# Keys permuted in their eviction, softmax scaling behind the next maximum, and 16 instead of 25 weight blocks cast ahead, in an eight-core transformer layer

## The chip, the cores and the metric

One Trainium2 chip, all 8 cores. Each core computes two of the 16 sequences with a full copy of the weights; the cores do not talk to each other. The time is that of the slowest core, in device microseconds. TensorE (PE), VectorE (DVE), ScalarE (ACT), GpSimd (POOL) and SyncE (SP) run their own instruction streams and wait for each other on semaphores. GpSimd and SyncE issue DMAs here: GpSimd those that turn float32 into bf16, SyncE all others.

## The reference

One layer, post-norm, float32 in and out, on x of 16 x 2048 x 1024:

```python
q, k, v = x @ wq_w.T + wq_b, x @ wk_w.T + wk_b, x @ wv_w.T + wv_b    # 16 heads of 64
A = softmax(einsum('bhik,bhjk->bhij', q, k) / 8)
x = layernorm(x + (A @ v) @ wo_w.T + wo_b)
h = silu((x @ w1.T) * w1_s) * ((x @ w2.T) * w2_s)                    # 1024 -> 4096
h = gelu((h @ h1.T) * h1_s); h = gelu((h @ h2.T) * h2_s)             # 4096 -> 4096, erf form
x = layernorm(x + (h @ w3.T) * w3_s)                                 # 4096 -> 1024
```

## The kernel before

**Stages.** A core first projects its two sequences (96 groups of 8 matmuls each), then runs eight panels (`p`, 0 to 7) of 512 tokens: output projection and first norm, the two gated matrices (W12, 64 groups of 8 matmuls), two hidden layers (H1, H2, 32 groups of 32 matmuls each) and W3 (8 groups of 32). A group `g` fills one of three PSUM banks `pF`; `peF` counts groups done, `evA` and `evV` their evictions by ACT and DVE. Between the groups stand the attention units, 512 in all: unit `u` is one head and 128 queries. Its scores (4 matmuls) fill `pS`, of which there is one; DVE takes the negated maximum `nm` (L830), ACT the exponential into one of three buffers `Eb` with the row sum (L757), DVE the reciprocal, the scaling and a transpose (L837, L839, L842), and SP moves the result to `ET` by four DMAs (L483, semaphore `sT0` to `sT2`). After eight units a values matmul (L676) reads `ET` and `Vt`. Units 0 to 63 lie in the projection, 24 positions apart.

**Order.** Every engine's stream is merged by `interleave` from several generators, each of which yields a position ahead of its instructions; the smallest position goes next. One matmul is one position, so `p_proj(g)` is 8g and `p_unit(u)` is 112 + 24u for the first 64 units. A number behind a position (`p_unit(u) + 22`) therefore says behind what else of the same engine an instruction is queued. Within its stream each engine is strictly in order.

**Projection.** `XT` holds a sequence transposed, in bf16, [128 features, 8 chunks k, 2048 tokens]. For a pair of heads `oc` there are 4 groups of Q (`w` = 0) and 4 of K (`w` = 1), one for each quarter `t4` (`g_qk`, `pe_qk`, L551). Q reads 512 neighbouring tokens. K is wanted in another order of tokens (pairs of tokens, dealt out over four blocks, as the DVE transposes in 32 x 32 blocks of pairs need it), and gets it by reading `XT` with a step: `XTk` takes 2 of every 8 tokens, so each K group needs all four quarters. ACT adds the bias and writes `stQK[0]` (L718) or `stQK[1]` (L721), SP stores them to `qTd` and `kTd`. V goes through DVE (L810) to `stV`, four buffers, and by SP to `vTd`. Units load `Kt`, `Qt`, `Vt` from there. `XT` of sequence 0 is cast straight from `xT` by GpSimd; that of sequence 1 is cast early to a bf16 copy `xT1b` in HBM (L359) and loaded by SP after the last group of sequence 0 (L381).

**Weights.** `wall` holds 90 blocks of 2 MB in float32: 16 of W12, 32 of H1, 32 of H2, 2 of Wo, 8 of W3. `wab` is a bf16 copy in HBM, 1 MB a block, which this launch makes. The ring `W` has 4 slots of one block; load `q` goes to slot q % 4 once the group that last used the slot is done. In panel 0 a block comes in one of two ways. A block of `AHEAD` (25: every fourth, and the last four of W3) was cast from `wall` to `wab` during the projection, in halves of 512 KB (L365), half i after the transfer of unit i, and SP loads it (L417). Any other is cast from `wall` straight into its slot by GpSimd (`cast_load`, L333), and SP stores the slot to `wab` (L430, `sp_stores`); the next load of that slot waits for the store as well. All panels after it load from `wab` only. The first two casts, of Wo, go into the ring early.

GpSimd's whole stream is one list in program order: loads of the first sequence, the two Wo blocks, `xT1b`, the 50 halves, the remaining 63 casts.

Of the kernel before, what the change touches and what calls it, by code (L numbers as in the profile page):

```python
# [26 lines left out]
AHEAD = sorted([b for b in range(B_WO) if b % 4 == 3] + [B_W3 + 3] + [B_W3 + 4 + i for i in range(4)])  # L27
# [10 lines left out]
def g_qk(s, oc, w, t4):  # L38
    return s * 96 + (24 * oc if oc < 2 else 32 + 8 * oc) + w * 4 + t4
# [59 lines left out]
def evacuations():  # L99
# [13 lines left out]
    for s in range(SEQ):  # L113
        for half in range(2):
            for jj in range(KC):
                dve(g_v(s, jj, half))
        for oc in range(DC):
            for w in range(2):
                for t4 in range(4):
                    act(g_qk(s, oc, w, t4))  # L120
# [69 lines left out]
def by_cast(b, p):  # L190

    return p == 0 and b not in AHEAD


def ring_values():

    landed, stored, kept = {}, {}, {}
    nc_, np_, ns_ = [0] * 4, [0] * 4, [0] * 4
    for q, b, p, _, _ in ring_loads():
        i = q % 4  # L200
        again = p == 0 and b in (B_WO, B_WO + 1) and b in kept
        if by_cast(b, p) and not again:
            nc_[i] += 16
            ns_[i] += 16
            landed[q], stored[q], kept[b] = (f"sWc{i}", nc_[i]), ns_[i], q
        else:
            np_[i] += 16
            landed[q] = (f"sW{i}", np_[i])
    return landed, stored, kept
# [14 lines left out]
def build():  # L224
# [14 lines left out]
    xT1b = dt("xT1b", [4, DC, 128, 512], BF16, kind="Internal").ap()  # L239
# [49 lines left out]
    names = ["small", "sWV0", "sWV1", "sX1", "peF", "peS", "peAV", "evA", "evV", "tanh", "dvM", "actE", "dvS",  # L289
# [8 lines left out]
    landed, stored, kept = ring_values()  # L298
# [23 lines left out]
    XTk = XT[:, :].rearrange("p (k t i c e) -> p k c t i e", k=DC, t=8, i=32, c=4, e=2)  # L322
# [14 lines left out]
    def _(g):  # L337
# [17 lines left out]
        ring = [(q, b, last) for q, b, p, last, _ in ring_loads() if q in stored]  # L355
        for q, b, last in ring[:2]:
            cast_load(g, q, b, last)
        for t4 in range(4):
# [12 lines left out]
    def sp_project(sy):  # L371
# [3 lines left out]
        for s in range(SEQ):  # L375
            if s == 1:
                yield p_proj(96)
                sy.wait_ge(H["sX1"], 64)
                sy.wait_ge(H["peF"], g_qk(0, DC - 1, 1, 3) + 1)
                for t4 in range(4):  # L380
                    sy.dma_start(out=XTq[:, t4],  # L381
                                 in_=xT1b[t4].rearrange("a p f -> p a f")).then_inc(H[f"sXU{t4}"], 16)
# [21 lines left out]
    def sp_weights(sy):  # L404
        for q, b, p, last, pos in ring_loads():
            if q in stored:
# [8 lines left out]
            elif p == 1 and b in kept or b >= B_WO and b in kept and p == 0:  # L415
                sy.wait_ge(H[f"sWs{kept[b] % 4}"], stored[kept[b]])
            sy.dma_start(out=W[:, (q % 4) * 4096:(q % 4 + 1) * 4096], in_=wab[b]).then_inc(H[f"sW{q % 4}"], 16)  # L417

    def sp_stores(sy):
        for b, q in sorted(kept.items(), key=lambda e: e[1]):  # L420
            if q < 4:
                yield p_proj(80) + q
            elif b < B_H1:
                yield p_panel(0) + 32 * b + 2
            elif b < B_WO:
                yield p_panel(0) + 512 + 32 * (b - B_H1) + 2
            else:
                yield p_w3(0) + 8 * (b - B_W3) + 2
# [110 lines left out]
    def pe_qk(t, s, oc):  # L539
        for w in range(2):  # L540
            for t4 in range(4):
                g = g_qk(s, oc, w, t4)
                yield p_proj(g)
                if s == 0 and w == 0 and t4 == 0:
                    t.wait_ge(H[f"sWQK{oc}"], 16)
                if oc == 0 and w == 0:
                    t.wait_ge(H[f"sX{'TU'[s]}{t4}"], 16)
                free_bank(t, g)
                for k in range(DC):
# [433 lines left out]
```

## Time and profile before

| | us |
|---|---|
| median of 3 runs | 6621.76 |
| lowest and highest | 6617.81, 6960.03 |
| profiled execution, its own time | 6631.47 |
| its span, slowest core (7) | 6629.5 |
| spans of the other cores | 6593.6 to 6618.3 |
| PE busy in the span | 6130.7 (92%) |
| DVE, ACT, POOL busy | 3036.3, 2149.2, 109.0 |

Durations are read from one profiled execution on its slowest core. A stretch is given in us from the span's start. "Busy" counts the time in which at least one instruction of the engine runs; for PE the ends of matmuls are modelled, so what it waited for tells more than the share. The DMA share is the mean over 16 DMA engines of the time that packets took and can pass 1 where packets of two queues overlap. In windows the busy times stand in the order PE, PEld (weight loads), DVE, ACT, POOL. Queue 0 carries what GpSimd issues, queue 1 what SyncE issues.

### The profile page before, as it was taken

How to read it: one execution, taken by the hardware profiler on the slowest of the kernel's cores; microseconds unless marked ns; L12 is line 12 of the kernel's file. 1: busy time of each engine (PE TensorE's matmuls, PEld its weight loads, DVE VectorE, ACT ScalarE, POOL GpSimd, SP SyncE). 2: the span in 40 equal slices, each digit the busy share in tenths (PEclk: the TensorE clock that was granted, in tenths of full speed). 3: DMA queues.
4: the chain of work that ended last, by engine and by line, in shares of the span. 5: the costliest groups of instructions: out<-in, count | busy, mean ns of one | idle time of the engine just before them, and what ended most of it. 6: DMA issues, size and time to landing. Idle time of an engine off the chain costs nothing.

```text
span 6629.5 us, 78067 instructions; the slowest of 8 cores (6593.6 to 6629.5 us)
## 1 busy us (share of the span) xinstructions
PE 6130.7 (92%) x28672; PEld 2540.6 (38%) x28672; DVE 3036.3 (46%) x3236; ACT 2149.2 (32%) x2416; POOL 109.0 (2%) x137
## 2 busy tenths in 40 slices
PE   5989688888999999998999999998999899999999
PEld 1222233333344334443344334443444334444444
DVE  1545653335644474446544574437544564443001
ACT  1333333332344334442334234432344234421000
POOL 1000000000000000000000000000000000000000
PEclk8989799999999999999999999999999999999999
DMA  9898599998666666666666666666666766664443
GB/s 154 180 190 174 149 257 253 250 254 253 190 201 202 223 195 197 206 201 217 194 201 199 225 188 199 201 202 217 189 205 201 225 191 198 205 218 152 153 165 139
DMA packets 635973, 1328.07 MB, mean 200 GB/s; under 512 B 90320, under 2 KB 495952, under 8 KB 543440
## 3 DMA queue, kind: packets, MB, share of 16 engines
q1 hardware_dynamic: 526976, 1214.02, 58.4%
q0 software_dynamic: 108624, 109.06, 12.0%
q8 instruction: 236, 3.87, 0.2%
q14 instruction: 137, 1.12, 0.1%
HBM read 1028.20 MB, written 157.29 MB: 179 GB/s over the span
## 4 chain that ended last, share of the span: by engine, by line
PE 74%; DMA 10%; DVE 7%; issue 5%; SPq 2%; ACT 2%; DVEq 0%; POOL 0%; ACTq 0%; POOLq 0%
PE pF L605 48%; PE pF L588 10%; PE pF L551 5%; DMA W<-wall 4%; PE pA L676 4%; PE pF L630 4%; PE pS L660 3%; DVE nm L830 3%; DMA vTd<-stV 2%; DMA ET<-Eb 1%; DVE Eb L839 1%; SPq L483 1%; PE pF L644 1%; DMA W<-wab 1%; DVE th L817 1%
## 5 line engine op out<-in xcount | busy, mean ns | idle before, releaser
L605 PE MATMUL pF<-Hb,W 128*128 128x512 bf16 x16384 | 3622.9, 381 | 83.7 <-DMA W<-wall 83.5
L605 PEld LDWEIGHTS pF<-Hb,W 128*128 128x128 bf16 x16384 | 1577.0, 98 | 2104.3 <-issue 272.2
L830 DVE TENSOR_REDUCE nm<-pS 128x1 f32<-128x2048 f32 x512 | 1166.8, 2279 | 1490.6 <-PE pS L660 1490.6
L757 ACT ACTIVATE Eb<-pS,nm 128x2048 bf16<-128x2048 f32 x512 | 1007.0, 1967 | 2158.6 <-DVE nm L830 2156.3
L588 PE MATMUL pF<-yT,W 128*128 128x512 bf16 x4096 | 930.6, 380 | 80.3 <-DVE th L817 66.0
L746 ACT ACTIVATE Hb<-pF,cc 128x512 bf16<-128x512 f32 x512 | 342.4, 686 | 1327.5 <-PE pF L605 1325.7
L842 DVE STREAM_TRANSPOSE Eb<-Eb 128x1024 f32<-128x1024 f32 x512 | 637.6, 1245 | 54.0
L588 PEld LDWEIGHTS pF<-yT,W 128*128 128x128 bf16 x4096 | 378.5, 96 | 625.0 <-issue 168.8
L690 ACT ACT_TABLE_LOAD x368 | 472.1, 1283 | 6.4
L837 DVE RECIPROCAL rz<-zs 128x1 f32<-128x1 f32 x512 | 82.7, 161 | 852.9 <-ACT Eb L757 850.6
L551 PE MATMUL pF<-XT,wqk_sb 128*128 128x512 bf16 x1024 | 371.5, 528 | 82.9 <-DMA XT<-xT 33.0
L839 DVE TENSOR_SCALAR Eb<-Eb,rz 128x2048 bf16<-128x2048 bf16 x512 | 386.4, 755 | 56.6 <-DVE rz L837 2.8
L660 PE MATMUL pS<-Kt,Qt 64*128 64x512 bf16 x2048 | 316.8, 388 | 69.2 <-ACT Eb L757 55.2
L737 ACT ACTIVATE th<-pF,sh 128x512 f32<-128x512 f32 x256 | 175.4, 685 | 489.0 <-PE pF L588 473.1
L630 PE MATMUL pF<-W,Hb 128*128 128x512 bf16 x1024 | 241.6, 396 | 65.3 <-DMA W<-wab 48.7
L676 PE MATMUL pA<-ET,Vt 128*64 128x512 bf16 x2048 | 253.3, 400 | 43.0 <-DMA ET<-Eb 43.0
L900 DVE TENSOR_TENSOR th<-pF,s3b_sb 128x512 f32<-128x512 f32 x64 | 43.5, 679 | 523.2 <-PE pF L630 518.3
L817 DVE SCALAR_TENSOR_TENSOR th<-th,pF 128x512 f32<-128x512 f32 x256 | 173.6, 678 | 179.4 <-ACT th L737 179.4
L551 PEld LDWEIGHTS pF<-XT,wqk_sb 128*128 128x128 bf16 x1024 | 108.1, 110 | 331.9 <-issue 288.3
L630 PE MATMUL pF<-Hb 128*128 128x512 bf16 x1024 | 225.4, 379 | 0.0
L823 DVE SCALAR_TENSOR_TENSOR Hb<-pF,s12h,th 128x512 bf16<-128x512 f32 x256 | 191.1, 746 | 60.5 <-PE pF L588 33.9
L676 PEld LDWEIGHTS pA<-ET,Vt 128*64 128x64 bf16 x2048 | 120.4, 112 | 173.3 <-issue 88.2
(39 smaller groups left out, 1339.0 us busy)
## 6 DMA issues: line engine op xcount, KB each, us to landing
W<-wab SPq DMA_DIRECT2D x623, 1024.0 KB, 5.7
ET<-Eb SPq DMA_DIRECT2D x2048, 128.0 KB, 3.2
W<-wall POOLq DMA_DIRECT2D x65, 1024.0 KB, 20.3
wab<-W SPq DMA_DIRECT2D x65, 1024.0 KB, 11.8
Kt<-kTd SPq DMA_DIRECT2D x128, 256.0 KB, 6.6
Vt<-vTd SPq DMA_DIRECT2D x64, 512.0 KB, 4.1
Hb<-wab SPq DMA_DIRECT2D x32, 1024.0 KB, 12.6
wab<-wall POOLq DMA_DIRECT2D x50, 512.0 KB, 9.8
```

What stands on the lines that cost most here:

```text
L551: ins = t.matmul(pF[g % 3][:, :], wqk_sb[:, o:o + 128], XTq[:, t4, k] if w == 0 else XTk[:, k, t4], start=(k == 0), stop=(k == DC - 1))
L588: ins = t.matmul(pF[g % 3][:, :], W[:, o:o + 128], yTv[:, :, k // 2, :, k % 2], start=(k == 0), stop=(k == DC - 1))
L605: ins = t.matmul(pF[g % 3][:, :], W[:, (q % 4) * 4096 + k * 128:(q % 4) * 4096 + (k + 1) * 128], src[:, k * 512:(k + 1) * 512], start=(k = ...
L630: ins = t.matmul(pF[g % 3][:, :], Hb0[:, k * 512 + qt * 128:k * 512 + (qt + 1) * 128], rhs, start=(k == 0), stop=(k == HC - 1))
L660: ins = t.matmul(pS[:, (half * 2 + c) * 512:(half * 2 + c + 1) * 512], Qt[hpg % 2][o:o + 64, h2 * 512 + qt * 128:h2 * 512 + (qt + 1) * 128 ...
L676: ins = t.matmul(pA[h2 * 64:h2 * 64 + 64, :], Vt[:, j * 128 + h2 * 64:j * 128 + h2 * 64 + 64], ETv[h2][:, :, j // 2, :, j % 2], start=(j = ...
L690: sc.preload_act_table_set(name)
L746: sc.activation(dst[:, c * 512:(c + 1) * 512], pF[g % 3][:, :], AF.Gelu, scale=hs_[:, layer * HC + c:layer * HC + c + 1]).then_inc(H["evA" ...
L757: sc.activation(Eb[u % 3][:, :], pS[:, :], AF.Exp, bias=nm[:, u % 4:u % 4 + 1], accum_out=zs[:, u % 4:u % 4 + 1]).then_inc(H["actE"], 1)
L830: v.tensor_reduce(nm[:, u % 4:u % 4 + 1], pS[:, :], axis=AX.X, op=ALU.max, negate=True).then_inc(H["dvM"], 1)
L839: a = own(v.tensor_single_scalar(Eb[u % 3][:, :], Eb[u % 3][:, :], rz[:, u % 4:u % 4 + 1], ALU.mult))
L842: v.transpose(pairs, pairs).then_inc(H["dvS"], 1)
```

## The change

- **Keys.** K groups read `XTq` like Q groups. The permutation of tokens is made in ACT's eviction instead: it reads the bank in order and writes pairs of elements to `stK`, a view of `stQK[1]` with four blocks of 512 elements.
- **The turn.** Since a K group now needs one quarter only, the groups of the last head pair of sequence 0 and of the first of sequence 1 go quarter by quarter, Q then K (`qk_order`). `xT1b` is gone. GpSimd casts each quarter of sequence 1 straight into `XT` as soon as its last K group is done; these four DMAs stand between halves 23 and 24 of the casts ahead.
- **Casts ahead.** 16 blocks instead of 25: every seventh of the ring's 84, and the last four of W3. Half i waits for the transfer of unit i + 2 instead of unit i. So 72 blocks instead of 63 are cast into the ring and stored (the two of Wo beside them as before); `PATTERN` allows stores in later panels but holds only 0.
- **Scaling.** `dve_scale` for the first 64 units stands at `p_unit(u) + 26`, behind the maximum of the next unit at `p_unit(u) + 25`.

```diff
-AHEAD = sorted([b for b in range(B_WO) if b % 4 == 3] + [B_W3 + 3] + [B_W3 + 4 + i for i in range(4)])
+RING = list(range(B_WO)) + list(range(B_W3, B_W3 + 4))
+AHEAD = [b for i, b in enumerate(RING) if i % 7 == 6] + [B_W3 + 4 + i for i in range(4)]
+PATTERN = [0]
+STORED_IN = {b: PATTERN[i % len(PATTERN)] for i, b in enumerate(b for b in RING if b not in AHEAD)}
...
 def g_qk(s, oc, w, t4):
-    return s * 96 + (24 * oc if oc < 2 else 32 + 8 * oc) + w * 4 + t4
+    turn = (s, oc) in ((0, DC - 1), (1, 0))
+    return s * 96 + (24 * oc if oc < 2 else 32 + 8 * oc) + (t4 * 2 + w if turn else w * 4 + t4)
+def qk_order(s, oc):
+    return sorted(((w, t4) for w in range(2) for t4 in range(4)), key=lambda e: g_qk(s, oc, *e))
...
-    XTk = XT[:, :].rearrange("p (k t i c e) -> p k c t i e", k=DC, t=8, i=32, c=4, e=2)
+    stK = stQK[1][:, :].rearrange("p (c r e) -> p r c e", c=4, r=256, e=2)
...
-        for t4 in range(4):
-            g.dma_start(out=xT1b[t4].rearrange("a p f -> p a f"),
-                        in_=xT[1, t4].rearrange("a p f -> p a f")).then_inc(H["sX1"], 16)
         hr = 2048 // RUN
-        for u in range(2 * len(AHEAD)):
-            b, h = AHEAD[u // 2], u % 2
+        for i in range(2 * len(AHEAD)):
+            b, h, u = AHEAD[i // 2], i % 2, i + 2
+            if i == 24:
+                for t4 in range(4):
+                    g.wait_ge(H["peF"], g_qk(0, DC - 1, 1, t4) + 1)
+                    g.dma_start(out=XTq[:, t4], in_=xT[1, t4].rearrange("a p f -> p a f")).then_inc(H[f"sXU{t4}"], 16)
             g.wait_ge(H[f"sT{u % 3}"], 64 * (u // 3 + 1))
...
-                                   XTq[:, t4, k] if w == 0 else XTk[:, k, t4],
+                ins = t.matmul(pF[g % 3][:, :], wqk_sb[:, o:o + 128], XTq[:, t4, k],
...
-                            ins = sc.activation(stQK[1][:, t4 * 512:(t4 + 1) * 512], pF[g % 3][:, :], AF.Identity,
+                        ins = sc.activation(stK[:, t4 * 64:(t4 + 1) * 64],
+                                            pF[g % 3][:, :].rearrange("p (r c e) -> p r c e", r=64, c=4, e=2), AF.Identity,
...
-            yield p_unit(u) + (22 if u < 64 else 25)
+            yield p_unit(u) + (26 if u < 64 else 25)
```

TensorE's list keeps the kinds and counts of all its rows. Three other places move. On DVE, in the second run of V groups of sequence 0, the list before has V evictions (`stV<-pF`) split around the scaling (`rz`, `Eb`, transpose), and the maximum (`nm<-pS`) last:

```order
L830 TENSOR_REDUCE nm<-pS 128x1
L810 TENSOR_TENSOR stV<-pF,bvb_sb 128x512 x2
L837 RECIPROCAL rz<-zs 128x1
L839 TENSOR_SCALAR Eb<-Eb,rz 128x2048
L842 STREAM_TRANSPOSE Eb<-Eb 128x1024
L810 TENSOR_TENSOR stV<-pF,bvb_sb 128x512
L830 TENSOR_REDUCE nm<-pS 128x1
L810 TENSOR_TENSOR stV<-pF,bvb_sb 128x512 x2
```

In the changed kernel, at the same place:

```order
L809 TENSOR_TENSOR stV<-pF,bvb_sb 128x512 x3
L829 TENSOR_REDUCE nm<-pS 128x1
L836 RECIPROCAL rz<-zs 128x1
L838 TENSOR_SCALAR Eb<-Eb,rz 128x2048
L841 STREAM_TRANSPOSE Eb<-Eb 128x1024
L809 TENSOR_TENSOR stV<-pF,bvb_sb 128x512 x3
L829 TENSOR_REDUCE nm<-pS 128x1
```

Three V evictions and the next maximum now stand ahead of reciprocal, scaling and transpose.

On POOL, the DMAs before, from the last weights of the projection (`wqk_sb`) and the two blocks of Wo (`W<-wall`) on:

```order
L339 DMA wqk_sb<-wqk 128x4x512 x6
L333 DMA W<-wall 128x8x512 x2
L359 DMA xT1b<-xT 128x8x512 x4
L365 DMA wab<-wall 128x4x512 x50
L333 DMA W<-wall 128x8x512 x63
```

and in the changed kernel:

```order
L346 DMA wqk_sb<-wqk 128x4x512 x6
L340 DMA W<-wall 128x8x512 x2
L373 DMA wab<-wall 128x4x512 x24
L371 DMA XT<-xT 128x8x512 x4
L373 DMA wab<-wall 128x4x512 x8
L340 DMA W<-wall 128x8x512 x72
```

The copy to `xT1b` is gone, the loads of `XT` stand behind 24 halves, and nine casts into the ring replace 18 halves.

On SP, at the turn between the sequences, before:

```order
L397 DMA qTd<-stQK 128x2048
L483 DMA ET<-Eb 128x1x512 x8
L401 DMA kTd<-stQK 128x1024 x2
L381 DMA XT<-xT1b 128x8x512 x4
L483 DMA ET<-Eb 128x1x512 x4
L454 DMA Kt<-kTd 64x2x1024
```

and in the changed kernel:

```order
L484 DMA ET<-Eb 128x1x512 x4
L398 DMA qTd<-stQK 128x2048
L484 DMA ET<-Eb 128x1x512 x4
L402 DMA kTd<-stQK 128x1024 x2
L484 DMA ET<-Eb 128x1x512 x4
L455 DMA Kt<-kTd 64x2x1024
```

The four loads of `XT` are gone, and transfers of units to `ET` and stores of Q and K follow each other one by one.

## Rows read from the trace of the kernel before

**Rows 1.** The page: its first line, and a group of section 5.

```profile
span 6629.5 us, 78067 instructions; the slowest of 8 cores (6593.6 to 6629.5 us)
...
L746 ACT ACTIVATE Hb<-pF,cc 128x512 bf16<-128x512 f32 x512 | 342.4, 686 | 1327.5 <-PE pF L605 1325.7
```

**Rows 2.** Windows of core 7: engines' busy time, then granted clock, DMA share, GB/s.

```profile
0.00:98.00 98.00, 47.31 (x139) 15.37 (x140) 6.76 (x11) 6.91 (x10) 16.79 (x24) 0.86 1.08 164
98.00:147.00 49.00, 23.39 (x67) 6.96 (x65) 13.92 (x16) 6.04 (x6) 0.75 (x1) 0.67 1.05 143
147.00:375.00 228.00, 212.93 (x773) 66.83 (x772) 121.44 (x122) 84.14 (x104) 17.63 (x24) 0.97 0.90 181
375.00:699.00 324.00, 275.28 (x1020) 88.16 (x1020) 163.26 (x164) 105.95 (x128) 20.14 (x27) 0.92 0.82 169
699.00:795.00 96.00, 34.66 (x154) 12.24 (x154) 65.95 (x74) 25.04 (x31) 0.88 (x1) 0.64 0.57 153
795.00:1648.00 853.00, 730.97 (x3403) 301.67 (x3402) 386.81 (x406) 269.62 (x295) 52.85 (x60) 0.94 1.04 253
1648.00:2377.00 729.00, 701.58 (x3393) 296.11 (x3392) 373.53 (x397) 265.93 (x292) 0.00 (x0) 0.99 0.65 204
```

**Rows 3.** Timeline of PE at the turn: start, us, line, count, idle before.

```profile
363.32 11.00 PE L551 MATMUL pF<-XT,wqk_sb 128*128 128x512 bf16 x24
...
386.87 3.57 PE L551 MATMUL pF<-XT,wqk_sb 128*128 128x512 bf16 x8 [12.01 <-DMA XT<-xT1b]
401.53 5.22 PE L551 MATMUL pF<-XT,wqk_sb 128*128 128x512 bf16 x16 [11.09 <-DMA XT<-xT1b]
```

**Rows 4.** Timeline of PE, DVE and ACT over one unit of Q groups, sequence 0.

```profile
253.79 5.35 PE L551 MATMUL pF<-XT,wqk_sb 128*128 128x512 bf16 x24
253.97 2.29 DVE L830 TENSOR_REDUCE nm<-pS 128x1 f32<-128x2048 f32 x1 [2.67 <-PE pS L660]
256.36 1.97 ACT L757 ACTIVATE Eb<-pS,nm 128x2048 bf16<-128x2048 f32 x1 [2.25 <-DVE nm L830]
...
258.79 0.75 DVE L839 TENSOR_SCALAR Eb<-Eb,rz 128x2048 bf16<-128x2048 bf16 x1
...
259.08 0.61 PE L660 MATMUL pS<-Kt,Qt 64*128 64x512 bf16 x4
...
259.64 1.25 DVE L842 STREAM_TRANSPOSE Eb<-Eb 128x1024 f32<-128x1024 f32 x1
...
260.81 2.25 DVE L830 TENSOR_REDUCE nm<-pS 128x1 f32<-128x2048 f32 x1
```

**Rows 5.** DMA, 0 to 147 us: queue, and a kind of store.

```profile
q0 software_dynamic: 17071, 17.15, 88.3%
...
vTd<-stV SPq DMA_DIRECT2D x13, 128.0 KB, 22.9
```

**Rows 6.** DMA 147 to 375 us: packets, MB, share of 16 engines; a transfer's landing.

```profile
q1 hardware_dynamic: 30154, 28.71, 46.0%
q0 software_dynamic: 12506, 12.42, 44.2%
...
ET<-Eb SPq DMA_DIRECT2D x100, 128.0 KB, 5.9
```

**Rows 7.** PE's waits, 0 to 147 us: total, times, longest.

```profile
PE pF L567 <- DVE stV L810: 29.9, 9, 7.0
```

**Rows 8.** DMA, 795 to 1648 us (panel 0): queue, and us to landing.

```profile
q0 software_dynamic: 62400, 62.92, 50.7%
...
wab<-W SPq DMA_DIRECT2D x62, 1024.0 KB, 11.8
W<-wall POOLq DMA_DIRECT2D x60, 1024.0 KB, 19.8
```

**Rows 9.** PE's longest wait, 795 to 1648 us.

```profile
PE pF L605 <- DMA W<-wall: 83.5, 18, 10.3
```

**Rows 10.** GpSimd's longest wait, 900 to 1600 us.

```profile
POOL W L333 <- DMA wab<-W: 452.3, 36, 45.6
```

More of the change, by code:

```diff
@@ L117, in evacuations @@
         for oc in range(DC):
-            for w in range(2):
-                for t4 in range(4):
-                    act(g_qk(s, oc, w, t4))
+            for w, t4 in qk_order(s, oc):
+                act(g_qk(s, oc, w, t4))
     for i in range(8):
@@ L187, in ring_loads @@
     return [(q, b, p, last.get(q - 4), pos.get(q - 4, 640)) for q, b, p in order]
-def by_cast(b, p):
-    return p == 0 and b not in AHEAD
 def ring_values():
-    landed, stored, kept = {}, {}, {}
+    landed, stored, kept, casts = {}, {}, {}, set()
     nc_, np_, ns_ = [0] * 4, [0] * 4, [0] * 4
@@ L200, in ring_values @@
         i = q % 4
-        again = p == 0 and b in (B_WO, B_WO + 1) and b in kept
-        if by_cast(b, p) and not again:
+        if b in STORED_IN and b not in kept:
             nc_[i] += 16
-            ns_[i] += 16
-            landed[q], stored[q], kept[b] = (f"sWc{i}", nc_[i]), ns_[i], q
+            landed[q] = (f"sWc{i}", nc_[i])
+            casts.add(q)
+            if STORED_IN[b] == p:
+                ns_[i] += 16
+                stored[q], kept[b] = ns_[i], (q, p)
         else:
@@ L208, in ring_values @@
             landed[q] = (f"sW{i}", np_[i])
-    return landed, stored, kept
+    return landed, stored, kept, casts
 def interleave(*streams):
@@ L297, in build @@
     ev = evacuations()
-    landed, stored, kept = ring_values()
+    landed, stored, kept, casts = ring_values()
     block = ctx.enter_context(nc.Block())
@@ L375, in sp_project @@
         for s in range(SEQ):
[L376 to L382, printed above, removed]
             for half in range(2):
@@ L405, in sp_weights @@
         for q, b, p, last, pos in ring_loads():
-            if q in stored:
+            if q in casts:
                 continue
@@ L539, in pe_qk @@
     def pe_qk(t, s, oc):
[L540 to L549, printed above, removed]
-                    o = oc * 2048 + w * 1024 + k * 128
-                    ins = t.matmul(pF[g % 3][:, :], wqk_sb[:, o:o + 128],
-                                   XTq[:, t4, k] if w == 0 else XTk[:, k, t4],
-                                   start=(k == 0), stop=(k == DC - 1))
-                ins.then_inc(H["peF"], 1)
+        for w, t4 in qk_order(s, oc):
+            g = g_qk(s, oc, w, t4)
+            yield p_proj(g)
+            if s == 0 and w == 0 and t4 == 0:
+                t.wait_ge(H[f"sWQK{oc}"], 16)
+            if oc == 0 and w == 0:
+                t.wait_ge(H[f"sX{'TU'[s]}{t4}"], 16)
+            free_bank(t, g)
+            for k in range(DC):
+                o = oc * 2048 + w * 1024 + k * 128
+                ins = t.matmul(pF[g % 3][:, :], wqk_sb[:, o:o + 128], XTq[:, t4, k],
+                               start=(k == 0), stop=(k == DC - 1))
+            ins.then_inc(H["peF"], 1)
     def pe_dense(t):
```

48 lines of the change are left out of this document (23 added, 25 removed).

## The prediction

> **What bounds the kernel now.** I read the page's first line, then stretches of the span cut where the work changes, then in each stretch the PE's waits, the DMA queues and the order of instructions in time. The profiled execution took 6631.47 us, its span is 6629.5 us [rows 1], so 2 us lie outside it; it stands 9.7 us above the median of the runs, 6621.76 us. Sums are made in the profiled time and the difference is then taken off that median.
>
> The stretches are cut at 98 us (last first-phase loads), 147, 375 (sequence 0 projected), 699 (sequence 1 projected), 795 (panel 0 starts), 1648 (panel 1 starts) and 2377 (panel 2 starts) [rows 2]. Three facts matter. From 147 to 375 us TensorE is busy 212.9 of 228 us, so its own instructions are the bound, with the DMA engines close behind at 0.90. From 375 to 699 us it is busy 275.3 of 324 us, DMA 0.82. Panel 0 takes 853 us and panel 1 729 us with the same matmuls: 124 us more, at a DMA share of 1.04 against 0.65. A share over 1 is possible because packets of two queues overlap; 1.08 is the highest of the stretches, so panel 0 is at the DMA engines' limit. From 1648 us on nothing of the change is left (the panels read the stored bf16 blocks as before), so everything must be decided before that.
>
> **Part 1: keys read without a step.** A K group now reads the same contiguous columns as a Q group. Before, 24 K matmuls took 11.00 us [rows 3] and 24 Q matmuls 5.35 us [rows 4], both at a granted clock near full (0.97 over the stretch): 458 against 223 ns each, 235 ns saved. A sequence has 8 head pairs x 4 groups x 8 = 256 K matmuls, 60 us. In sequence 0 the first 32 ran while the loads were still landing, so 224, 53 us, count in the stretch from 147 us.
> Sequence 0, 147 to 375: PE work falls from 213 to 160 us. What is late next is DMA: 0.90 x 228 = 205 us of work in the 16 engines, of which queue 0 (casts) has 44.2% for 12506 packets [rows 6], that is 0.442 x 228 x 16 / 12506 = 0.129 us a packet. The casts ahead here stay one half block per unit (24 before, 24 now). At the share of 1.05 seen from 98 to 147 us the 205 us need 195, at 1.0 they need 205. I take 198: **-30 us**; bounds -53 (all of the K time) and -5 (the DMA share stays at 0.92).
> Sequence 1, 375 to 699: DMA work is 0.82 x 324 = 266 us. Seventeen of 25 half casts are gone (25 before, 8 now): 17 x 512 packets x 0.129 / 16 = -70 us; the XT casts come in, 4096 packets, +33 us; the bf16 reload of XT goes, 4096 packets of queue 1 at 0.460 x 228 x 16 / 30154 = 0.056 us, -14 us. 215 us remain, under the 324 - 60 = 264 us that are left, so DMA doesn't bind and the K time counts in full: -60 us.
>
> **Part 2: the turn between the sequences.** Before, TensorE waited 12.0 and 11.1 us for XT, which SyncE loaded from the bf16 copy after the last group of sequence 0 [rows 3]. Now GpSimd casts each quarter straight into XT once its groups are done, and the group order (token quarter outside, Q and K inside) lets quarter 0 be freed 6 groups early. But these four DMAs stand behind half cast 23 in GpSimd's order, and that waits for the turn of unit 25. The scores of unit 26 stand 4 groups ahead of the sequence's end, 7 us at 1.8 us a group; its maximum and then the scaling of unit 25 end some 5.5 us after them (0.61 + 2.29 + 2.2 and the steps between), the transfer lands 5.9 us later [rows 6]: about 4 us after the last group of sequence 0. Then a half cast (4 us) and four quarters of 1024 x 0.129 / 16 = 8.3 us each: they land some 17, 25, 34 and 42 us after it, the two groups of the last end at 46, where 8 groups without waits need 14. Loss 32 us against 23 now: **+9 us**; bounds -20 (quarter 0 there in time) and +30.
>
> **Part 3: the copy xT1b goes.** Its 4096 cast packets are 33 us of queue 0 at the head. From 0 to 147 us queue 0 holds 88.3% of the engines' time and a store of V takes 22.9 us to land [rows 5]; TensorE waited 29.9 us for V evictions [rows 7], which waited for these stores. The other 12288 packets take 12288 x 0.883 x 147 / 17071 = 93 us, so the queue runs dry some 33 us earlier, and the rest of the V groups goes at the pace of a later stretch. **-25 us**; bounds 0 and -33.
>
> **Part 4: scaling behind the next maximum.** In projection the vector engine scaled unit u before the maximum of u+1. In [rows 4] the scores of the next unit start at 259.08, the maximum only at 260.81, when the transpose (259.64 + 1.25) is over; the scores take 0.61 us, so 1.1 us is lost where K does not stretch the unit. Now the maximum goes first. Where TensorE has nothing but scores (four units between 699 us and the output projection) a unit's chain loses the scaling, 0.75 + 1.25 + 0.2 us, less the 0.6 us of the scores beside it: 1.6 x 4 = **-6 us**. In sequence 1 I give it another **-6 us** (some six units at 1.1). Against it: the transfer of unit u to ET now leaves one maximum later, and the values matmul, the exponential three units on and, on SyncE, the V stores behind it wait for it. With landings of 5.9 us and three Eb buffers there is room of one unit. Bounds 0 and -25 for both.
>
> Sum of the projection: -30 - 60 + 9 - 25 - 12 = -118 us.
>
> **Part 5: 72 blocks cast in panel 0 instead of 63.** Two of each were loaded early, so 61 become 70. In panel 0 queue 0 moved 62400 packets in 50.7% of 853 us [rows 8]: 0.111 us each, 7.1 us of 16 engines a block. Each of the nine also stores its block (1 MB) instead of loading it, which evens out. 9 x 7.1 = 64 us more on 1.04 x 853 = 887 us. If the share rises to the 1.08 of the first stretch, 951 us last 880 us: +27 us. If it stays at 1.04: +61 us. **+44 us**; bounds 0 and +150 (below). The cost is already visible as 83.5 us in which TensorE waited for W from wall [rows 9].
>
> **Part 6: evicting K with a permutation.** 64 activations of 512 columns now write pairs 1,024 B apart. The trace has an eviction of 512 columns at 0.686 us [rows 1] and one of 2048 at 1.97 us [rows 4]; the step is 0.84 ns a column. Nothing in it shows such a write. I take 0; if each column took the 2.05 times of the K matmuls, an eviction would last 1.13 us, 0.45 us more, 64 of them 29 us on an engine that is busy 84 of 228 us. On the path at most one such delay per exponential: +10 us.
> The Trainium skill, page "SBUF — State Buffer", section "Door 1: The DMA port swizzle", says that SBUF is accessed in lines of 16 bytes and that an access pattern which changes line at each access pays a penalty. By that rule the K matmuls (4 of each 16 bytes used) were slow, as the 458 against 223 ns show, but the new write would be slow as well. By the rule part 6 costs up to the 10 us above and the forecast would be 6558; by the rows alone it costs 0.
>
> **Sum.** -118 + 44 = -74 us, 1.1%. 6621.8 - 74 = 6548 us.
>
> **Rivals.**
> 1. *The first panel hides its casts* (26%). A ring slot that is cast goes cast, store, cast: 19.8 + 11.8 = 31.6 us against four blocks of 9.4 us, 37.6 us. Three slots of four ran this chain in every round before (the fourth was always a block cast ahead), now all four do in most rounds, and if the chain and not the engines' total sets the pace nothing is lost: 6504 us. For it: GpSimd waited 452 us for stores in 36 waits [rows 10]. Against it: the share of 1.04.
> 2. *DMA binds everywhere* (16%). The transfers set sequence 0, and the faster units only queue: -10 there, -10 at the head, -40 in sequence 1 with the turn, -6 in the tail, and the full +61: -5, 6617 us. For it: shares of 0.90 to 1.08. Against it: TensorE was busy 93% from 147 us.
> 3. *Slower: the ring loses its free slot* (6%). GpSimd is in order and one wait for a store was 452.3 / 36 = 12.6 us. If the fourth slot adds one such wait to each of 16 rounds in the two hidden layers, that is +202 us instead of +44: 6706 us. It decides from +118 us in panel 0 on, 1.6 us a block more over some 74 blocks.
> 4. *The permuted eviction is slow* (5%): 6558 us.
> My forecast has 47%. A measurement of this kernel can tell about 2% from no change, 132 us. Faster than 6489 us needs rival 1 with the projection near its lower bounds: 15%. Slower than 6754 us needs more than rival 3: 2%. Within: 83%. The range, from rival 1 with another 30 us off to rival 2: 6470 to 6620 us.
>
> **What would show it.** K and Q matmuls at one pace, near 223 ns; sequence 0 ending near 320 us and sequence 1 near 587; PE idle at the turn of some 30 us on XT; panel 0 near 897 us with a DMA share of 1.05 or more and PE waits for W near 120 us; L830's maximum 0.7 us behind its scores; K evictions at 0.69 us. Wrong, if panel 0 stays under 865 us (rival 1), if sequence 0 still takes 215 us from 147 us on (rival 2), if panel 0 passes 970 us (rival 3), or if K evictions pass 1 us (rival 4).

## The result and the profile after

The changed kernel is faster by 0.4%: the ratio of its runs to those of the kernel before is 0.9957, with a 95% interval of 0.9937 to 0.9977, that is some 28 us (15 to 42). The interval leaves out no change, but the change is far below 2%. Forecast was 0.9888, 74 us. The direction was right, the size was 2.6 times too large. (Plain medians are not compared, here or below, and some rows below name the cores that they are read from, since in some executions a part of the cores ran at a lower granted clock than the rest, and these are left out.) The profiled execution took 6598.40 us, against 6631.47 us before.

One core is not enough to place a difference of this size, since the slowest core is another one (4 instead of 7). So the stages are read from the cores one by one, each from ScalarE's order of instructions: the ends of the 8th, 16th, 64th and 128th Q or K eviction, and the start of the first tanh of a panel. The table has means over the eight cores, in us.

| stage | before | after | difference | forecast |
|---|---|---|---|---|
| head: to the end of the first pair of heads | 61.4 | 54.1 | -7.3 | |
| head: to the end of the second pair | 112.1 | 81.9 | -30.1 | -25 |
| rest of sequence 0 | 199.4 | 199.6 | +0.2 | -30 |
| turn and sequence 1 | 316.6 | 276.5 | -40.1 | -60 + 9 - 6 = -57 |
| to the first tanh of panel 0 | 95.0 | 92.5 | -2.4 | -6 |
| panel 0 | 851.3 | 898.3 | +47.0 | +44 |
| panel 1 | 728.0 | 728.8 | +0.8 | 0 |

Panel 1 starts 33 us earlier, which fits the ratio. The forecasts of the second and third row were cut at 147 us and not at the end of the second pair (176 us on core 7), so a part of the -30 belongs to the second row. The three rows up to the end of sequence 0 together can be compared without this: -55 forecast, -37 measured.

The windows of the changed kernel, core 4, cut at 98 us and then at the core's own marks (engines' busy time for PE, PEld, DVE, ACT, POOL, then granted clock, DMA share, GB/s), to be read beside [rows 2]:

```profile
98.00:134.00 36.00, 29.42 (x132) 11.10 (x132) 26.13 (x28) 14.76 (x18) 0.76 (x1) 0.95 0.57 137
134.00:336.00 202.00, 147.68 (x686) 57.30 (x684) 103.22 (x104) 73.10 (x91) 16.15 (x22) 0.87 0.90 179
336.00:612.00 276.00, 211.26 (x1024) 83.51 (x1024) 161.20 (x164) 104.99 (x128) 12.04 (x16) 0.93 0.77 167
612.00:706.00 94.00, 34.74 (x162) 12.54 (x158) 68.08 (x77) 25.08 (x31) 1.75 (x2) 0.67 0.65 170
706.00:1614.00 908.00, 745.49 (x3397) 304.03 (x3396) 387.06 (x407) 269.41 (x295) 60.34 (x68) 0.92 1.05 248
1614.00:2345.00 731.00, 701.48 (x3393) 296.29 (x3392) 374.05 (x397) 266.04 (x292) 0.00 (x0) 0.99 0.69 203
```

In the second row the promised time has left TensorE: 686 matmuls keep it busy 147.7 us in the rest of sequence 0, where on core 7 693 matmuls took 186.2 us before, between its own marks at 176 and 375 us:

```profile
176.00:375.00 199.00, 186.20 (x693) 59.24 (x691) 104.65 (x104) 72.99 (x91) 14.69 (x20) 0.97 0.92 183
```

But the stretch is 202 us against 199. The DMA share did not rise to 1.05 as I had assumed; it stands at 0.90 against 0.92, with 179 GB/s against 183. And the granted clock fell from 0.97 to 0.87. What TensorE waited for there in the changed kernel (total, times, longest):

```profile
PE pS L659 <- DMA Qt<-qTd: 20.6, 2, 11.0
PE pF L551 <- ACT stQK L719: 11.8, 2, 7.7
PE pF L566 <- DVE stV L809: 8.3, 4, 3.3
PE pF L551 <- ACT stQK L716: 7.4, 2, 6.4
PE pF L551 <- DVE stV L809: 5.1, 2, 3.8
```

Before, between its own marks:

```profile
PE pF L567 <- DVE stV L810: 6.1, 4, 3.1
PE pF L551 <- DVE stV L810: 5.8, 2, 3.2
```

Now it waits for the next heads' `Qt`, and for evictions (L716, L719) that in their turn wait for stores of Q and K to land. As a mean over the cores TensorE was busy 37 us less in this stage and waited 38 us more. The DMAs of that stretch, in kind, size and us to landing:

```profile
q1 hardware_dynamic: 25598, 25.08, 45.4%
q0 software_dynamic: 11088, 11.01, 44.1%
...
ET<-Eb SPq DMA_DIRECT2D x87, 128.0 KB, 5.3
...
Kt<-kTd SPq DMA_DIRECT2D x6, 256.0 KB, 10.3
...
Qt<-qTd SPq DMA_DIRECT2D x6, 128.0 KB, 11.0
```

Queue 0, the half casts, has 44.1% of the engines' time for 22 half blocks.

At the turn (PE's timeline, then GpSimd's: start, us, line, count, idle before):

```profile
335.12 0.60 PE L659 MATMUL pS<-Kt,Qt 64*128 64x512 bf16 x4
362.32 6.06 PE L551 MATMUL pF<-XT,wqk_sb 128*128 128x512 bf16 x16 [26.59 <-DMA XT<-xT]
...
375.59 3.61 PE L551 MATMUL pF<-XT,wqk_sb 128*128 128x512 bf16 x16 [2.11 <-DMA XT<-xT]
...
382.41 3.61 PE L551 MATMUL pF<-XT,wqk_sb 128*128 128x512 bf16 x16 [2.67 <-DMA XT<-xT]
```

```profile
335.34 0.74 POOL L373 DMA_DIRECT2D wab<-wall  x1 [23.13 <-DMA ET<-Eb]
342.39 0.74 POOL L373 DMA_DIRECT2D wab<-wall  x1 [6.32 <-DMA ET<-Eb]
343.12 3.53 POOL L371 DMA_DIRECT2D XT<-xT  x4
```

The four XT loads are issued at 343 us, 8 us after the last group of sequence 0, behind two half casts. TensorE waits 26.6, 2.1 and 2.7 us, and V begins 50 us after the sequence's end, as it did before with slower K groups.

In sequence 1 as a whole TensorE was busy 60 us less, as forecast (mean of the cores). It waited 20 us more: 8 us more for XT (29.8 against 21.4), which is the forecast's +9, and 11 us more for evictions of V (30.4 against 19.4), which the sum had at nothing.

Panel 0, to be read beside [rows 8, 9]: queue 0 and landings, then TensorE's waits.

```profile
q0 software_dynamic: 70720, 71.31, 54.4%
...
wab<-W SPq DMA_DIRECT2D x71, 1024.0 KB, 12.4
W<-wall POOLq DMA_DIRECT2D x68, 1024.0 KB, 23.0
```

```profile
PE pF L604 <- DMA W<-wall: 102.4, 26, 9.2
...
PE pF L629 <- DMA W<-wall: 13.4, 2, 7.8
...
PE pF L587 <- DMA W<-wall: 6.1, 2, 4.5
```

A cast into the ring now lands after 23.0 us instead of 19.8, a store after 12.4 instead of 11.8, and the DMA share is 1.05, near the 1.04 of before. The price of nine blocks at 7.1 us, of which I had taken the middle between two assumed shares (27 and 61 us), came out within 3 us.

Two parts did what they said. Nearly every matmul of Q and K has the same pace (duration of one, min, median, max, in ns; first before, then after: the median falls from 629 to 379 since half of them were K before), and ScalarE's permuting eviction costs 13 ns more than the plain one beside it (busy, mean ns):

```profile
L551 PE MATMUL pF<-XT,wqk_sb x896: 376/629/634, 219.3 to 698.5; 128*128 128x512 bf16 x180
```

```profile
L551 PE MATMUL pF<-XT,wqk_sb x896: 376/379/634, 189.7 to 611.4; 128*128 128x512 bf16 x180
```

```profile
L719 ACT ACTIVATE stQK<-pF,cc 128x512 bf16<-128x512 f32 x57 | 38.0, 700 | 32.9 <-DMA kTd<-stQK 17.0 <-PE pF L551 15.8
L716 ACT ACTIVATE stQK<-pF,bq 128x512 bf16<-128x512 f32 x56 | 36.3, 687 | 67.5 <-PE pF L551 46.0 <-DMA qTd<-stQK 21.4
```

### The profile page after: what moved, and what is told of

The parts are those of the page before. It is cut to its first block, busy times and chain, and to the rows that moved or that the text cites. A ratio compares the mean times of both kernels' runs of the same rounds, so it can differ in the third digit from the quotient of the medians.

```text
span 6596.9 us, 78056 instructions; the slowest of 8 cores (6560.0 to 6596.9 us)
## 1 busy us (share of the span) xinstructions
PE 6017.3 (91%) x28672; PEld 2532.5 (38%) x28672; DVE 3032.2 (46%) x3236; ACT 2148.3 (33%) x2416; POOL 104.4 (2%) x128
## 4 chain that ended last, share of the span: by engine, by line
PE 70%; DMA 13%; DVE 7%; issue 5%; SPq 2%; ACT 2%; DVEq 0%; POOL 0%; ACTq 0%; POOLq 0%
PE pF L604 47%; PE pF L587 9%; DMA W<-wall 5%; PE pA L675 4%; PE pF L629 4%; PE pS L659 3%; DVE nm L829 3%; DMA ET<-Eb 2%; PE pF L551 2%; DMA wab<-W 2%; SPq L484 1%; DMA XT<-xT 1%; DMA vTd<-stV 1%; DVE Eb L838 1%; PE pF L643 1%
## 5 line engine op out<-in xcount | busy, mean ns | idle before, releaser
L604 PE MATMUL pF<-Hb,W 128*128 128x512 bf16 x16384 | 3631.9, 381 | 105.4 <-DMA W<-wall 102.4
L551 PE MATMUL pF<-XT,wqk_sb 128*128 128x512 bf16 x1024 | 250.6, 402 | 104.6 <-DMA XT<-xT 61.9
## 6 DMA issues: line engine op xcount, KB each, us to landing
wab<-W SPq DMA_DIRECT2D x74, 1024.0 KB, 12.4
```

The source lines that it names most:

```text
L551: ins = t.matmul(pF[g % 3][:, :], wqk_sb[:, o:o + 128], XTq[:, t4, k], start=(k == 0), stop=(k == DC - 1))
L604: ins = t.matmul(pF[g % 3][:, :], W[:, (q % 4) * 4096 + k * 128:(q % 4) * 4096 + (k + 1) * 128], src[:, k * 512:(k + 1) * 512], start=(k = ...
```

## The experiments

Two theories of the missing time of sequence 0 were set up. **A**: the casts ahead fill the DMA engines of sequence 0, so what TensorE saves turns into waits for landings. **B**: the scaling that was moved back delays each transfer to `ET` and eats the gain. (The expectations of later runs call B, once scale_only had borne it out, theory C, and theory D says that this delay costs only where landings are long.) Of each run the times by stage are means over the cores of one execution, worked out as above; "start of panel 1" is their sum up to there. The second column has the half casts that GpSimd issued in sequence 0 (from the end of the second pair on) and in sequence 1. Differences are to the changed kernel where nothing else is said. The cores of one execution lie up to 14 us apart in sequence 0 and 17 us in panel 0 (after), so a difference of about 3 us is at the edge of what these means can tell.

| kernel | half casts | head | sequence 0 | sequence 1 | to panel 0 | panel 0 | start of panel 1 |
|---|---|---|---|---|---|---|---|
| before | 20, 25 | 173.4 | 199.4 | 316.6 | 95.0 | 851.3 | 1635.7 |
| after | 22, 9 | 136.0 | 199.6 | 276.5 | 92.5 | 898.3 | 1602.9 |
| keys_only | 22, 25 | 167.0 | 183.3 | 283.1 | 94.9 | 849.3 | 1577.6 |
| scale_only | 21, 25 | 174.1 | 202.7 | 329.0 | 91.2 | 847.1 | 1644.2 |
| ahead25 | 22, 27 | 135.1 | 194.8 | 304.3 | 90.8 | 850.2 | 1575.2 |
| xt_early | 19, 12 | 135.8 | 193.0 | 270.8 | 92.0 | 898.1 | 1589.8 |
| scale22 | 21, 9 | 134.0 | 189.8 | 279.6 | 96.7 | 901.3 | 1601.5 |
| casts_late | 0, 28 | 135.7 | 160.5 | 281.7 | 114.6 | 904.1 | 1596.5 |
| store_p01 (cores 0 to 3) | 22, 9 | 136.8 | 195.2 | 277.5 | 92.1 | 808.0 | 1509.6 |
| best_a | 18, 12 | 133.8 | 190.9 | 278.2 | 96.1 | 807.2 | 1506.1 |
| best_b | 4, 28 | 136.1 | 163.5 | 286.1 | 96.1 | 811.5 | 1493.4 |
| best_d | 4, 28 | 135.6 | 166.3 | 297.7 | 92.8 | 809.5 | 1501.9 |

**keys_only.** The kernel before with the keys' part alone.

```diff
-                                   XTq[:, t4, k] if w == 0 else XTk[:, k, t4],
+                                   XTq[:, t4, k],
...
-                            ins = sc.activation(stQK[1][:, t4 * 512:(t4 + 1) * 512], pF[g % 3][:, :], AF.Identity,
+                            ins = sc.activation(stK[:, t4 * 64:(t4 + 1) * 64],
+                                                pF[g % 3][:, :].rearrange("p (r c e) -> p r c e", r=64, c=4, e=2), AF.Identity,
```

> The kernel before with one part of the change: K groups read XT in order and the eviction permutes. Theory A (in the second half of sequence 0 the DMA engines, at 0.90 to 0.92 of their time, set the pace, and the time TensorE saves there turns into waits): the first pair of heads 7 us shorter, the rest of sequence 0 shorter by at most 8 us, sequence 1 shorter by 40 to 50 us, panel 0 within 5 us of the 851 us of before; in all 50 to 65 us faster, ratio 0.990 to 0.992. Theory B (the later scaling, not DMA, ate the gain in sequence 0 of the changed kernel): sequence 0 shorter by 30 us or more as forecast, all in all 85 us or more faster, ratio 0.987 or less. In both, a K eviction takes 0.69 to 0.70 us.

Measured against before: head -6.5, sequence 0 -16, sequence 1 -33.5, panel 0 -2 us; start of panel 1 58 us earlier. Its slowest core took 6578.0 us, and the kernel before on that chip 6619.7 us. Sequence 0 lies between the two theories (A said 8 at most, B 30 or more). The 192 K matmuls of this stage save 45 us at 235 ns each; the rest of that went into waits and clock, seen in this window of its slowest core (DMA share 0.96, clock 0.92) between its marks at 168 and 356 us:

```profile
168.00:356.00 188.00, 143.24 (x680) 56.70 (x678) 104.42 (x105) 73.09 (x90) 16.16 (x22) 0.92 0.96 194
```

So the share of 0.90 was not a ceiling for this stretch: with as many half casts it went to 0.96 here. More striking: this one part alone is 25 us further ahead at panel 1 than the whole change. The other three parts together lose.

**scale_only.** The kernel before with `p_unit(u) + 26`.

```diff
-            yield p_unit(u) + (22 if u < 64 else 25)
+            yield p_unit(u) + (26 if u < 64 else 25)
```

> The kernel before with one part of the change: in the projection the scaling of unit u behind the maximum of unit u+1. Theory A (DMA sets sequence 0): no stage of the projection moves by more than 5 us, the time from the last projection group to panel 0 is 3 us shorter, ratio 0.999 to 1.001. Theory B (a later transfer to ET costs more than the earlier maximum gives): projection 10 to 30 us longer, ratio 1.0015 to 1.005.

Measured against before: sequence 0 +3, sequence 1 +12, the stretch to panel 0 -3.7 us. Four executions took 6628.4 to 6641.7 us beside one of 6619.7. This lies with theory B: the late scaling does cost, some 16 us in the two sequences, and gives back only the 4 us where TensorE has nothing but scores.

**scale22.** The changed kernel with the scaling back in its old place (26 becomes 22).

> The changed kernel with the scaling of the first 64 units back ahead of the next maximum. Theory C (scaling late delays every transfer to ET, and with it GpSimd's and TensorE's next steps, and costs more than the early maximum gives; before alone it cost 4 us in sequence 0 and 12 in sequence 1): sequence 0 shorter by 8 to 18 us against the 201.5 us of the changed kernel, sequence 1 shorter by 6 to 20 us, the stretch to panel 0 longer by 3 us, in all 12 to 30 us faster than the changed kernel. Rival (the late scaling pays once the K groups are short, as the prediction had it): sequence 0 and 1 longer by 5 us or more each.

Measured: sequence 0 -9.8 us, sequence 1 +3.1, the stretch to panel 0 +4.2; with the scatter of panel 0 only 1 us at panel 1. Half of the expectation came: in sequence 0, full of casts, the late scaling cost 10 us; in sequence 1, with 9 half casts left, it gained 3. So theory B explains a third of the missing 30 us, and in sequence 0 only.

**casts_late.** The changed kernel with no half cast in sequence 0.

```diff
-            b, h, u = AHEAD[i // 2], i % 2, i + 2
-            if i == 24:
+            b, h, u = AHEAD[i // 2], i % 2, i + 28
+            if i == 0:
```

> The changed kernel with all 32 half casts and the four loads of XT moved behind each other: no half cast in sequence 0, the XT loads wait only for their groups, half i follows the transfer of unit i + 28, all in sequence 1. Theory A (24 half casts of 4.1 us fill the DMA engines of sequence 0 to 0.90 and set its pace): sequence 0 from the second pair of heads on falls from 201.5 us to 160 to 175 us at a DMA share of 0.7, TensorE's waits for Qt and stores of Q and K nearly gone; sequence 1 grows by 10 to 40 us. Rival (SyncE's order and the softmax chain set it, not the casts): sequence 0 stays above 190 us.

Measured: sequence 0 160.5 us, 39 us less, which is theory A's number. Its window (core 2, cut 2 us behind and 4 us behind the core's own marks), to be put beside the second row of the changed kernel above, and what TensorE still waited for:

```profile
136.00:297.00 161.00, 137.15 (x681) 55.77 (x692) 104.49 (x106) 74.15 (x91) 3.51 (x4) 0.98 0.68 170
```

```profile
PE pF L551 <- ACT stQK L719: 8.9, 2, 8.6
PE pF L566 <- DVE stV L809: 7.4, 4, 1.8
...
PE pS L659 <- DMA Qt<-qTd: 1.6, 1, 1.6
```

```profile
q0 software_dynamic: 2595, 2.62, 11.7%
...
ET<-Eb SPq DMA_DIRECT2D x84, 128.0 KB, 2.8
...
Kt<-kTd SPq DMA_DIRECT2D x6, 256.0 KB, 3.8
```

About the same number of matmuls, 681 and 686, take 137 us instead of 148, at a granted clock of 0.98 instead of 0.87; a transfer to `ET` lands in 2.8 us instead of 5.3, `Kt` in 3.8 instead of 10.3. The late scaling was still in. Sequence 1 took 20 more half casts for +5 us, with the XT loads at the turn no longer queued behind casts. The expectation missed the tail: the stretch to panel 0 grew by 22 us, since the last half casts and the first casts into the ring were queued within some 14 us, just when the last units needed their transfers (timeline of GpSimd; then PE's wait in that stretch, which in the changed kernel was 14.4 us):

```profile
585.35 0.73 POOL L373 DMA_DIRECT2D wab<-wall  x1 [10.29 <-DMA ET<-Eb]
586.62 0.74 POOL L373 DMA_DIRECT2D wab<-wall  x1 [0.54 <-DMA ET<-Eb]
598.99 0.73 POOL L373 DMA_DIRECT2D wab<-wall  x1 [11.62 <-DMA ET<-Eb]
599.71 1.78 POOL L340 DMA_DIRECT2D W<-wall  x2
```

```profile
PE pA L675 <- DMA ET<-Eb: 33.5, 1, 33.5
```

So of the 39 us some 6 are left at the start of panel 1 (panel 0, in which nothing was changed, read 6 us longer).

**xt_early.** The changed kernel with the XT loads ahead of half 20 (`if i == 20`).

> The changed kernel with the four loads of XT for sequence 1 ahead of half cast 20 instead of 24, so that no wait for the transfer of unit 25 stands ahead of them. Theory A (the turn is late because GpSimd reaches the loads 8 us after the last group, behind two half casts): the first load is issued some 8 us ahead of the last group of sequence 0, TensorE's waits for XT fall from 31 us to 10 to 18 us, in all 12 to 20 us faster than the changed kernel, ratio to before 0.992 to 0.994. Rival (the four transfers of 8.3 us each are the limit wherever they stand, or their traffic delays the last units of sequence 0): waits stay above 25 us, no faster than the changed kernel.

Measured: sequence 0 -6.5, sequence 1 -5.7, 13 us in all at panel 1, within the expectation's 12 to 20. On core 4 its first XT load is issued at 314.4 us, 28 us ahead of the end of the last group, and the waits for XT are gone; TensorE waits instead 6.5 and 4.2 us for evictions behind stores. Since three half casts also left sequence 0 for the turn, a part of the gain is that of casts_late.

**ahead25.** The changed kernel with the 25 blocks of before cast ahead.

```diff
-AHEAD = [b for i, b in enumerate(RING) if i % 7 == 6] + [B_W3 + 4 + i for i in range(4)]
+AHEAD = sorted([b for b in range(B_WO) if b % 4 == 3] + [B_W3 + 3] + [B_W3 + 4 + i for i in range(4)])
```

> The changed kernel with the 25 blocks cast ahead of the kernel before (63 cast into the ring instead of 72). Theory A (nine blocks cost the first panel 48 us because its DMA engines are full): panel 0 back to 851 us plus or minus 5. The 18 more half casts fall in sequence 1, whose DMA share rises from 0.77 to about 1.0, and it grows by 10 to 30 us: in all 18 to 38 us faster than the changed kernel, ratio to the kernel before 0.990 to 0.993. Rival (sequence 1 has the room and hides them): sequence 1 grows by under 5 us, 45 us faster than the changed kernel, ratio about 0.989. Rival (panel 0 is set by the chain of cast, store, cast in a slot and not by the engines' total): panel 0 stays above 880 us, and the kernel is no faster than the changed one.

Measured: panel 0 850.2 us, 48 us less; sequence 1 +28, sequence 0 -5; 28 us earlier at panel 1. Two executions took 6568.6 and 6569.1 us. So nine blocks cost 5.3 us each in panel 0 and 28 / 9 = 3.1 us each in sequence 1, and the move to the panel lost 20 us between those two stages. The cost of panel 0 is therefore that of the nine blocks and of nothing else in the change. This run doesn't part the engines' total from the chain of a slot, since it brings back both the fewer casts and the fourth slot without one.

**store_p01.** The changed kernel with `PATTERN = [0, 1]`: half of the 72 blocks are cast again and stored in panel 1.

> The changed kernel with every other of the 72 blocks not stored in panel 0 but cast again and stored in panel 1 (36 stores of 1 MB out of panel 0; 36 casts and stores into panel 1, whose DMA share is 0.69). Theory A (panel 0 is bound by the total work of its DMA engines): 36 stores of about 3.5 us of all engines are 125 us, panel 0 falls from 899 to 800 to 840 us; panel 1 rises from 729 to 740 to 780 us; both together 30 to 70 us shorter. Rival (a slot's chain sets the pace: a block without a store still waits in GpSimd's order behind those with one): panel 0 above 870 us, both together no shorter.

Measured: panel 0 -90 us (808.0), panel 1 +44 (773.2, against 728.8), both together 46 us shorter. One execution took 6542.3 us. Windows of core 2 for its panels 0 and 1, and the queues and a cast's landing in panel 0:

```profile
698.00:1498.00 800.00, 718.49 (x3340) 301.74 (x3395) 387.78 (x408) 268.35 (x295) 61.98 (x70) 0.96 1.05 233
1498.00:2263.00 765.00, 706.06 (x3339) 299.24 (x3392) 375.06 (x397) 265.91 (x293) 30.14 (x34) 0.97 0.91 243
```

```profile
q0 software_dynamic: 72800, 73.40, 61.3%
q1 hardware_dynamic: 57217, 112.76, 43.5%
...
W<-wall POOLq DMA_DIRECT2D x70, 1024.0 KB, 18.1
```

The DMA share of panel 0 is 1.05 as before, with fewer bytes (187 MB instead of 225): 36 stores gone shorten the panel, 2.5 us each. Share times length is 885 us of work before, 943 after and 848 here, and the panel follows it. That fits theory A for the panel, full engines. It is not shown apart from the chain of a slot (cast, store, next cast): GpSimd's waits for a store fell as well, from 542 us on core 4 to 150 us on core 2, and no run takes work out without shortening this chain. TensorE waits 23.9 us for W in the hidden layers instead of 102.4.

**best_a.** scale22, xt_early and store_p01 together.

> Three edits of the changed kernel together: scaling back ahead of the maximum, XT loads ahead of half 20, every other block stored in panel 1. If theories A and C hold and the effects add: 15 us from the turn, 12 to 30 us from the scaling, 30 to 70 us from panels 0 and 1, so 60 to 110 us faster than the changed kernel, ratio to the kernel before 0.979 to 0.987.

Measured: 97 us earlier at panel 1 than the changed kernel, of which panel 1 takes 44 back, so some 52 us in all, less than the 60 to 110 expected; ratio to before 0.9861, interval 0.9816 to 0.9906, three executions of 6534.3 to 6548.0 us. It beats both kernels. The gains of scale22 and xt_early in sequence 0 did not add (190.9 us, where each alone gave 189.8 and 193.0).

**best_b.** best_a with the casts moved out of sequence 0, but not into the tail.

```diff
-            b, h, u = AHEAD[i // 2], i % 2, i + 2
-            if i == 20:
+            b, h, u = AHEAD[i // 2], i % 2, i + 20
+            if i == 4:
```

> The three edits of best_a, with half cast i behind the transfer of unit i + 20 instead of i + 2 and the XT loads ahead of half 4. The half casts leave most of sequence 0 and end at unit 51, 12 units ahead of the tail, so that they don't meet the first casts into the ring (which in casts_late made the stretch to panel 0 22 us longer). Theory A: sequence 0 falls from 191 us (best_a) to 165 to 178 us, sequence 1 stays within 8 us of 278 us, the stretch to panel 0 within 4 us of 96 us, panels 0 and 1 together within 8 us of 1581 us: 8 to 25 us faster than best_a, ratio to the kernel before 0.982 to 0.985. Rival (the moved casts only carry their cost to sequence 1): sequence 1 longer by as much as sequence 0 is shorter.

Measured against best_a: sequence 0 163.5 us (-27, for 14 half casts fewer), sequence 1 +8, the stretch to panel 0 unchanged. The mean span of all eight cores is 6506.3 us against 6523.9 of best_a, 18 us less. Two executions took 6526.0 and 6550.0 us, too few for an interval. The rival, in which the casts only carry their cost along, is out.

**store_p012** and **best_c** have `PATTERN = [0, 1, 2]` in the changed kernel and in best_b.

> The changed kernel with a third of the 72 blocks stored in each of panels 0, 1 and 2 (48 stores out of panel 0, 48 casts into panel 1, 24 into panel 2). Theory A (total work of the DMA engines): store_p01 took 91 us off panel 0 with 36 stores, 2.5 us each, and put 43 us on panel 1; here panel 0 falls by 100 to 125 us to 775 to 800 us, panel 1 takes 770 to 810 us, panel 2 rises from 729 by 10 to 40 us: the three together within 15 us of store_p01's. Rival (below some load only the casts' own landing counts): panel 0 no shorter than the 808 us of store_p01.

> best_b with stores dealt over panels 0, 1 and 2. Theory A: as best_b, within 15 us either way, since what panel 0 gives is put on panels 1 and 2.

On the four cores of store_p012 that can be read in panels 0 and 1 (0, 1, 6 and 7), panel 0 takes 790.0 us, 18 less than in store_p01, which is within theory A's 775 to 800 and against the rival (no shorter than 808). Panel 1 takes 752.9 us, less than the 770 expected. Twelve stores fewer give 1.5 us each here, where the first 36 gave 2.5. Its panel 2 can't be read. Of best_c cores 4 to 7 take for panels 0, 1 and 2 794, 754 and 748 us, 2296 together, against 811, 770 and 727, 2308, of best_b. That is within the expected 15 us; whether it is a gain stays open.

**best_d.** best_b with the late scaling again (22 becomes 26).

> best_b with the scaling behind the next maximum again, as in the changed kernel. Theory D (the later transfer to ET costs only where landings are long, that is where casts fill sequence 0; casts_late with the late scaling already took 161 us there, best_b with the early one 162): sequence 0 within 4 us of 162 us, the stretch to panel 0 4 us shorter, the whole within 8 us of best_b. Rival (the late scaling costs by its order alone): sequence 0 8 us or more longer than 162 us.

Measured: sequence 0 166.3 us, 3 more than best_b, sequence 1 297.7 us, 12 more, the stretch to panel 0 3 less, 8.5 us later at panel 1. Ratio to before 0.9813, a wide interval of 0.9684 to 0.9942, three executions of 6528.0 to 6539.2 us. In sequence 0 this is theory D's side; the whole, 8.5 us at panel 1 and 10.7 in the mean span, is a little over its 8 us. Together with scale_only and scale22 (read backwards): the late scaling cost 10 to 12 us in a sequence with 21 to 28 half casts (12, 10, 12), 3 in sequence 0 with as many casts but slow K groups, 3 in one with 4, and gained 3 in sequence 1 with 9. The landing of a transfer to `ET` goes the same way: 4.9 us in sequence 0 and 3.0 in sequence 1 of the changed kernel, 2.9 and 5.9 in best_d (mean of the cores' medians). So it costs mostly where casts lengthen the landings.

## Why the prediction was wrong

The step that failed is in part 1: "At the share of 1.05 seen from 98 to 147 us the 205 us need 195 ... I take 198: -30 us". It took the sum of DMA work as a floor that TensorE's saving would reach. The stretch stayed at 199.6 us with a share of 0.90 (+0.2). TensorE's busy time did fall, by 37 us, and its waits rose by 38: for `Qt`, and for evictions that wait for stores of the head pair before. These are small transfers on which the next step depends, and they share the engines with half casts. casts_late shows the cause: the same work without casts took 39 us less, and best_b, with 14 half casts fewer than best_a, 27 us less. It is not that a share of 0.90 can't be passed: keys_only, with as many half casts, ran at 0.96 and got 16 us. Of the 16 us by which it is ahead of the changed kernel, 10 are the late scaling (scale22); the other 6 stay open. My bound for this term, -5, did not hold it either.

Sequence 1 was mis-sized too, by 17 us: the K time left TensorE in full, but 11 us of it came back as waits for V evictions, which the sum did not have.

Point by point:

- **Head, -25**: measured -37. The 30 us to the second pair of heads are the xT1b term, whose bound was -33: keys_only, which keeps xT1b, has 113.4 us there, as before with 112.1, and scale22, ahead25 and casts_late, which take back one other part each, keep the gain. The other 7.3 us are K groups of the first pair, which I had dropped as running beside the loads; keys_only has them too.
- **K in sequence 1, -60**: TensorE's busy time fell by 60 us, and turn and sequence together gave 40. keys_only, which still has the 25 half casts, gave 33.5 there. The 18 half casts that ahead25 puts back cost 28 us, so their leaving was needed, but DMA room alone did not make the K time count in full.
- **Turn, +9**: the loads were issued 8 us after the last group instead of 4, and the wait for XT grew by 8 us, as forecast. xt_early took 13 us off, of which a part is that of three half casts fewer in sequence 0.
- **Late scaling, -12**: wrong in sign in the projection. The gain was counted from the one unit of [rows 4], where 1.1 us are lost; but in the kernel before the maximum started more than 1 us behind the start of its scores in only 9 of 22 units of sequence 0 and 14 of 32 of sequence 1, and 0.72 us behind in most of the others. The tail gained 2 to 4 us instead of 6. And the later transfer I had written down as a doubt without a price: it cost 10 us in sequence 0 (scale22). The net of this part is 2 to 3 us lost instead of 12 gained.
- **Panel 0, +44**: +47; ahead25 shows that the nine blocks cost it. That the term came so near is in part luck, as it was the middle of two assumed shares, 27 and 61 us. Full engines fit all runs (a share of 1.02 to 1.06 at 174 to 225 MB). Rival 1 (hidden, under 865 us) and rival 3 (the free slot of the ring, over 970 us) are out by the size; that the chain of a slot has no part in it was not shown.
- **Eviction, 0**: 700 against 687 ns, and rival 4 is out. The rule of the Trainium skill ("SBUF — State Buffer", "Door 1: The DMA port swizzle") on lines of 16 bytes fits TensorE's reads here, 458 against 223 ns; for ScalarE's writes the measurement decides against it.
- **Rival 2**, DMA binds everywhere, was nearest: -5 in all, where -33 came at the start of panel 1. It had sequence 0 nearly right (-10 against 0), sequence 1 with the turn right (-40), and the head too small (-10 against -37).

What stays open: in sequence 0, xt_early and scale22 removed 7 and 10 us and together no more; I did not find which wait they share. Of the 10 to 12 us that the late scaling costs, how much comes through ET landings and how much through SyncE's order was not tried.

## What to carry to other kernels

Time freed on an engine is worth little in a stretch whose DMA engines are at 0.9 and whose small transfers share them with bulk ones: here 16 of 45 us at best, and nothing in the whole change. First move the transfers that can run elsewhere, then make the engine faster. Price optional transfers (casts ahead, copies) by stage and in sum: the same block cost 5.3 us in the first panel and 3.1 in sequence 1; 22 half casts cost 39 us in sequence 0, but moved to sequence 1 they took back 5 us there and 22 in the tail, and only 8 us (14 half casts) when they ended ahead of the tail. Panel 1, with a third of its DMA time free, took 36 stores and their casts for 44 us, and panel 0 gave 90 back. When an instruction is moved behind another, write down a price for everyone who waits for it, not just a doubt, and count in how many units the gain is there.

## What the runs showed of the hardware

- A matmul whose moving operand takes 4 of every 16 bytes in bf16 ran at 458 ns against 223 ns; ScalarE writing pairs 1,024 B apart took 700 against 687 ns for 512 columns.
- Small transfers land later beside half casts though the DMA share is below 1: with 22 half casts in 202 us (share 0.90) a transfer of 128 KB to `ET` took 5.3 us and a load of 256 KB 10.3 us, without them (share 0.68) 2.8 and 3.8 us. The share itself was no limit there: the same stretch ran at 0.90 in the changed kernel and at 0.96 in keys_only. In panel 0, where most bytes move in transfers of 1 MB, it stood at 1.02 to 1.06 in every variant wherever the granted clock was 0.92 or more.
- TensorE's granted clock fell with the gaps: 0.97 before, 0.87 in the changed kernel's sequence 0 with 54 us of waits, 0.98 without casts. About the same matmuls kept it busy 148 us in the second case and 137 us in the third, so by this estimate some 11 of the 39 us were clock.
